# Scores of a cross attention from 16-bit halves of a scaled context and of a scaled q' instead of rounded 32-bit halves

### Which function is being tuned?

```python
q = (text_hidden @ Wq).reshape(B, T_text, N_HEADS, HEAD_DIM).transpose(0, 2, 1, 3)
k = (vision_tokens @ Wk).reshape(B, T_vis, N_KV_HEADS, HEAD_DIM).transpose(0, 2, 1, 3)
v = (vision_tokens @ Wv).reshape(B, T_vis, N_KV_HEADS, HEAD_DIM).transpose(0, 2, 1, 3)
k = jnp.repeat(k, GROUPS, axis=1)
v = jnp.repeat(v, GROUPS, axis=1)
scores = jnp.einsum('bhtd,bhsd->bhts', q, k) / scale
scores = jnp.where(mask, scores, -jnp.inf)
attn = jax.nn.softmax(scores, axis=-1)
out = jnp.einsum('bhts,bhsd->bhtd', attn, v)
return out.transpose(0, 2, 1, 3).reshape(B, T_text, N_HEADS * HEAD_DIM) @ Wo
```

### Which lines change?

The sum of the absolute values of the raw turned context gives a power of two for each row, which now scales both 16-bit halves of the turned context; ScalarE makes the high half and VectorE, no longer GpSimd, the low one. For q' VectorE reduces each task's bank to row maxima; a matmul with ones sums them over the partitions, in three groups of pairs, and six small VectorE steps make the scale of each pair. GpSimd makes the high half of q', VectorE the low one. The scale goes into the factor of the exponential and of the negated maximum. The mask's two passes move from VectorE to GpSimd, ten preparation tasks stand before the first scores instead of five, and the second row's context steps have other chunks. The mask constant changes from 2^100 to 2^60, and some semaphores in the expert ranking are merged.

```diff
-        o = r_ctx(2 * B * KB * P * 4)
-        ctxT_hi = sb("ctxT_hi", [P, B, KEYS], f32r, o)
-        ctxT_lo = sb("ctxT_lo", [P, B, KEYS], f32r, o)
+        ctxT16_hi, ctxT16_lo = [], []
+        for b in range(B):
+            o = r_ctx((2 * B + b) * KB * P * 4)
+            ctxT16_hi.append(sb(f"ctxT16_hi{b}", [P, KEYS], f16, o))
+            ctxT16_lo.append(sb(f"ctxT16_lo{b}", [P, KEYS], f16, o))
...
-        qs_hi = sb("qs_hi", [P, 2, 2 * P], f32r, o)
-        qs_lo = sb("qs_lo", [P, 2, 2 * P], f32r, o)
+        qs_hi = sb("qs_hi", [P, 2, 2 * P], f16, o)
+        qs_lo = sb("qs_lo", [P, 2, 2 * P], f16, o)
...
-        prep = [("hT", 0), ("q", 0), ("q", 1), ("qp", 0), ("qp", 1), ("q", 2), ("q", 3), ("qp", 2), ("q", 4), ("qp", 3),
+        prep = [("hT", 0), ("q", 0), ("q", 1), ("qp", 0), ("qp", 1), ("q", 2), ("q", 3), ("qp", 2), ("qp", 3), ("q", 4),
                 ("q", 5), ("qp", 4), ("q", 6), ("qp", 5), ("q", 7), ("qp", 6), ("qp", 7)]
-        AHEAD = 5
+        AHEAD = 10
+
+
+
+        Q_GROUPS, SUM_BANK = ((0, 2), (2, G), (G, PAIRS)), (0, 2, 4)
+
...
-        ROUND_AT, SPLIT_AT = [(), (36, 38, 40, 42)], [(), (37, 39, 41, 43)]
-        ABS_AT = [(), (44, 46, 48, 50)]
-        UP_AT, SPREAD_AT = (1, 51), (3, 55)
-        SCALE_AT, LOW_AT = [(5, 7, 9, 11), (56, 58, 60, 62)], [(6, 8, 10, 12), (57, 59, 61, 63)]
-
-        POWER_BANK, SCALED_BANK = (7, 5), (6, 4)
+        ABS_AT, UP_AT, SPREAD_AT = [(), (13, 17, 21, 25)], 27, (2, 29)
+        HIGH_AT, SPLIT_AT = [(), (36, 40, 44, 48)], [(), (37, 41, 45, 49)]
+        SCALE_AT, LOW_AT = [(5, 7, 9, 11), (50, 54, 58, 62)], [(6, 8, 10, 12), (51, 55, 59, 63)]
+
+        SUM_AT = (None, 8, 30)
+
+        POWER_BANK, SCALED_BANK, ABS_BANK = (7, 5), (6, 4), (1, 5)
...
-            def split_ctxT(j):
-                raw, hi, lo = ctxT_part(j)
-                pool.wait_ge(ctx_rounded, j + 1)
-                pool.tensor_tensor(lo, raw, hi.bitcast(f32), ALU.subtract).then_inc(ctx_split, 1)
-
-            def split_q(m):
+            def mask_step(b):
+                pool.wait_ge(mask_in[b], 16)
+                pool.tensor_scalar(mask_bias[:, b, :], mask_u8[b][:, :], 1.0, MASKED, ALU.subtract, ALU.mult).then_inc(mask_ready, 1)
+
+            def high_q(m):
                 if m >= 2:
                     pool.wait_ge(scores_ready, 8 * (m - 1))
                 if m < G:
                     s, v = evacuated(("qp", m))
                     pool.wait_ge(s, v)
-                src = qp[:, m * 2 * P:(m + 1) * 2 * P]
-                pool.tensor_copy(qs_hi[:, m % 2, :], src).then_inc(q_hi_ready, 1)
-                pool.wait_ge(q_hi_ready, m + 1)
-                pool.tensor_tensor(qs_lo[:, m % 2, :], src, qs_hi[:, m % 2, :].bitcast(f32), ALU.subtract).then_inc(q_split_ready, 1)
+                pool.wait_ge(q_scale_ready, group_of(m) + 1)
+                pool.tensor_scalar(qs_hi[:, m % 2, :], qp[:, m * 2 * P:(m + 1) * 2 * P], q_mul[:, m:m + 1], None, ALU.mult)\
+                    .then_inc(q_hi_ready, 1)
...
-            for j in range(2):
-                split_ctxT(j)
-            split_q(0)
-            for j in range(2, 4):
-                split_ctxT(j)
-            split_q(1)
+            mask_step(0)
+            high_q(0)
+            high_q(1)
+            mask_step(1)
 
             def body(m):
+                if m >= 1 and live(m + 1):
+                    high_q(m + 1)
                 if live(m - 1):
                     low_p16(m - 1, 2)
                     low_p16(m - 1, 3)
-                if m >= 1 and live(m + 1):
-                    split_q(m + 1)
...
+            def sum_q(n):
+
+                first, end = Q_GROUPS[n]
+                pe.wait_ge(q_top_ready, n + 1)
+                pe.wait_ge(ones_set, 1)
+                pe.matmul(bank(SUM_BANK[n], end - first), ones[:, :], q_top[:, first:end], start=True, stop=True).then_inc(q_summed, 1)
...
+                if prep[k] == ("q", 3):
+                    sum_q(0)
...
+                    pe.wait_ge(q_scale_ready, 2)
...
-                        pe.matmul(dst, qh, ctxT_hi[:, b, keys], start=True, stop=False)
-                        pe.matmul(dst, qh, ctxT_lo[:, b, keys], start=False, stop=False)
-                        mm = pe.matmul(dst, ql, ctxT_hi[:, b, keys], start=False, stop=True)
+                        pe.matmul(dst, qh, ctxT16_hi[b][:, keys], start=True, stop=False)
+                        pe.matmul(dst, qh, ctxT16_lo[b][:, keys], start=False, stop=False)
+                        mm = pe.matmul(dst, ql, ctxT16_hi[b][:, keys], start=False, stop=True)
...
+                    if 8 * m + i in SUM_AT:
+                        if 8 * m + i == SUM_AT[1]:
+
+                            s, v = evacuated(prep[13])
+                            pe.wait_ge(s, v)
+                        sum_q(SUM_AT.index(8 * m + i))
...
-            def round_ctxT(j):
-                raw, hi, lo = ctxT_part(j)
-                if j % 4 == 0:
-                    act.wait_ge(ctx_in[j // 2], 16)
-                if j == 4:
-
-                    act.wait_ge(wprime_pe, G)
-                act.activation(hi, raw, ACT.Copy).then_inc(ctx_rounded, 1)
-
             def add_abs(j):
 
                 b, n = j // 4, j % 4
                 raw, hi, lo = ctxT_part(j)
-                if n:
+                if n == 0:
+                    act.wait_ge(ctx_in[j // 2], 16)
+                else:
                     act.wait_ge(abs_ready, j)
-                act.activation(bank(POWER_BANK[b]), hi.bitcast(f32), ACT.Abs, accum_out=ctx_abs[:, b, n:n + 1]).then_inc(abs_ready, 1)
+                act.activation(bank(ABS_BANK[b]), raw, ACT.Abs, accum_out=ctx_abs[:, b, n:n + 1]).then_inc(abs_ready, 1)
+
+            def high_ctxT(j):
+                b = j // 4
+                raw, hi, lo = ctxT_part(j)
+                act.wait_ge(scale_ready, b + 1)
+                if j == 4:
+
+                    act.wait_ge(wprime_pe, G)
+                act.activation(hi, raw, ACT.Copy, scale=ctx_up[:, b:b + 1]).then_inc(ctxT_hi_ready, 1)
...
-                act.activation(part, part, ACT.Exp, bias=neg_max[:, p % 2, h:h + 1], scale=SCALE,
+                act.activation(part, part, ACT.Exp, bias=neg_max[:, p % 2, h:h + 1], scale=q_scale[:, p:p + 1],
...
-            round_ctxT(0)
-            round_ctxT(1)
+            add_abs(0)
             task_step(prep.index(("q", 0)))
-            round_ctxT(2)
-            round_ctxT(3)
+            add_abs(1)
             task_step(prep.index(("q", 1)))
-            act.wait_ge(ctx_rounded, 4)
-            for j in range(4):
-                add_abs(j)
+            add_abs(2)
+            add_abs(3)
+            task_step(prep.index(("q", 2)))
+            high_ctxT(0)
+            high_ctxT(1)
+            task_step(prep.index(("q", 3)))
+            high_ctxT(2)
+            high_ctxT(3)
+            task_step(prep.index(("q", 4)))
...
-            def mask_step(b):
-                dve.wait_ge(mask_in[b], 16)
-                dve.tensor_scalar(mask_bias[:, b, :], mask_u8[b][:, :], 1.0, MASKED, ALU.subtract, ALU.mult).then_inc(mask_ready, 1)
+            def low_ctxT(j):
+                b = j // 4
+                raw, hi, lo = ctxT_part(j)
+                dve.wait_ge(scale_ready, b + 1)
+                dve.wait_ge(ctxT_hi_ready, j + 1)
+                dve.scalar_tensor_tensor(out=lo, in0=raw, scalar=ctx_up[:, b:b + 1], in1=hi, op0=ALU.mult, op1=ALU.subtract)\
+                    .then_inc(ctxT_lo_ready, 1)
+
+            def top_q(n):
+
+                first, end = Q_GROUPS[n]
+                b = first // G
+                dve.wait_ge(q_max_ready, G if n else 2)
+                dve.wait_ge(ctx_down_ready, b + 1)
+                dve.tensor_scalar(q_top[:, first:end], q_max[:, first:end], ctx_down[:, b:b + 1], None, ALU.mult).then_inc(q_top_ready, 1)
+
+            def scale_q(n):
+                first, end = Q_GROUPS[n]
+                b, cols = first // G, slice(first, end)
+                dve.wait_ge(q_summed, n + 1)
+                dve.tensor_scalar(q_sum[:, cols], bank(SUM_BANK[n], end - first), Q_TINY, None, ALU.max).then_inc(q_steps, 1)
+                dve.wait_ge(q_steps, 3 * n + 1)
+                dve.tensor_scalar(q_exp[:, cols].bitcast(i32), q_sum[:, cols].bitcast(i32), EXP_BITS, None, ALU.bitwise_and)\
+                    .then_inc(q_steps, 1)
+                dve.wait_ge(q_steps, 3 * n + 2)
+                dve.tensor_scalar(q_up[:, cols].bitcast(i32), q_exp[:, cols].bitcast(i32), -1.0, (254 + TOP) * ONE_EXP,
+                                  ALU.mult, ALU.add).then_inc(q_steps, 1)
+                dve.tensor_scalar(q_scale[:, cols], q_exp[:, cols], SCALE * 2.0 ** -TOP, None, ALU.mult)
+                dve.tensor_scalar(q_neg[:, cols], q_exp[:, cols], -SCALE * 2.0 ** -TOP, None, ALU.mult)
+                dve.wait_ge(q_steps, 3 * n + 3)
+                dve.tensor_scalar(q_mul[:, cols], q_up[:, cols], ctx_down[:, b:b + 1], None, ALU.mult).then_inc(q_scale_ready, 1)
+
```

(115 more changed lines are left out.)

### What did one profiled run look like?

One profiled execution on the slowest core, in us unless ns is written; L12 is line 12 of the kernel. 1 busy time (PEld: TensorE's weight loads), 2 busy tenths in 40 slices (PEclk: granted clock), 3 DMA queues, 4 the chain that ended last, 5 costly groups with the idle time before them and its releaser, 6 DMA issues.

```text
span 315.3 us, 5913 instructions
## 1 busy us (share of the span) xinstructions
PE 297.9 (95%) x1936; PEld 230.4 (73%) x1936; DVE 218.5 (69%) x687; ACT 216.6 (69%) x415; POOL 188.1 (60%) x204
## 2 busy tenths in 40 slices
PE   7899999999999999799999999899999968999996
PEld 6587767777777677577776667677779846879994
DVE  4467986755866798637685884878586446987666
ACT  2717797778989769847787578689685223784642
POOL 3732687786999988995898988357865012000000
PEclk9999999999999999979999999989999988999999
DMA  7999879789999899999999968886989991000000
GB/s 239 385 411 322 151 138 183 148 168 158 154 158 178 165 169 224 188 189 178 171 176 165 218 126 171 196 104 132 154 167 139 287 373 54 0 3 0 3 17 17
DMA packets 143550, 51.83 MB, mean 164 GB/s; under 512 B 136472, under 2 KB 139296, under 8 KB 142752
## 3 DMA queue, kind: packets, MB, share of 16 engines
q1 hardware_dynamic: 143232, 51.20, 77.7%
q10 hardware_dynamic: 288, 0.26, 0.2%
HBM read 17.63 MB, written 0.26 MB: 57 GB/s over the span
## 4 chain that ended last, share of the span: by engine, by line
PE 58%; DVE 12%; POOL 12%; issue 6%; DMA 5%; ACT 5%; SPq 0%; DVEq 0%; ACTq 0%; POOLq 0%
POOL p L1007 7%; PE ps L852 6%; PE ps L1126 6%; PE ps L1150 6%; PE ps L1128 6%; PE ps L1127 6%; PE ps L1151 5%; PE ps L1152 5%; DVE scores L1378 3%; DMA pT<-p 3%; PE ps L871 3%; PE ps L1080 3%; POOL ctxT_lo L989 3%; DMA ctxT_s<-in_ctx_turned_dram 2%; PE ps L745 2%
## 5 line engine op out<-in xcount | busy, mean ns | idle before, releaser
L1007 POOL TENSOR_TENSOR p<-scores,p 128x512 f16<-128x512 f32 x128 | 146.4, 1171 | 48.7 <-ACT p L1222 48.5
L1378 DVE CUSTOM_DVE_ANT_0 scores<-ps,mask_bias,row_max 128x512 f32<-128x512 f32 x96 | 71.9, 749 | 47.6 <-PE ps L1128 44.7
L1215 ACT ACTIVATE scores<-scores,neg_max 128x1024 f32<-128x1024 f32 x64 | 73.0, 1141 | 21.4 <-DVE neg_max L1383 21.3
L1150 PE MATMUL ps<-pT,ctx_hi 128*128 128x256 f16 x256 | 71.8, 280 | 2.4 <-DMA pT<-p 2.3
L1151 PE MATMUL ps<-pT,ctx_hi 128*128 128x256 f16 x256 | 70.7, 276 | 0.0
L1152 PE MATMUL ps<-pT,ctx_lo 128*128 128x256 f16 x256 | 70.7, 276 | 0.0
L1222 ACT ACTIVATE p<-scores 128x1024 f16<-128x1024 f32 x64 | 67.5, 1054 | 2.6 <-DMA pT<-p 1.2
L1126 PE MATMUL ps<-ctxT_hi,qs_hi 128*128 128x512 f32 x128 | 63.5, 496 | 3.1 <-DVE row_max L1378 1.9
L1128 PE MATMUL ps<-ctxT_hi,qs_lo 128*128 128x512 f32 x128 | 51.2, 400 | 0.0
L1127 PE MATMUL ps<-ctxT_lo,qs_hi 128*128 128x512 f32 x128 | 50.9, 398 | 0.0
L1150 PEld LDWEIGHTS ps<-pT,ctx_hi 128*128 128x128 f16 x256 | 25.2, 98 | 34.7 <-issue 30.7
(11 more groups left out here) (168 smaller groups left out, 491.1 us busy)
## 6 DMA issues: line engine op xcount, KB each, us to landing
wq_s<-in_L_xattn_Wq_dram SPq DMA_DIRECT2D x4, 512.0 KB, 9.8
ctxT_s<-in_ctx_turned_dram SPq DMA_DIRECT2D x2, 1024.0 KB, 10.4
ctx_s<-in_ctx_dram SPq DMA_DIRECT2D x2, 1024.0 KB, 12.9
wo_s<-in_L_xattn_Wo_dram SPq DMA_DIRECT2D x2, 1024.0 KB, 15.8
pT<-p SPq DMA_TRANSPOSE x128, 3.3
gu_b<-_L_ffn_gate_up_proj_dram SPq DMA_DIRECT2D x4, 512.0 KB, 6.8
gu_a<-_L_ffn_gate_up_proj_dram SPq DMA_DIRECT2D x3, 512.0 KB, 4.1
down_b__114<-in_L_ffn_down_proj_dram SPq DMA_DIRECT2D x6, 256.0 KB, 8.1
```

Of the source, the lines that this page charges most:

```text
L1007: last = pool.tensor_tensor(p16[:, q, 1, keys], scores[:, q // 2, q % 2 * QUARTER:(q % 2 + 1) * QUARTER][:, keys], p16[:, q, 0, keys], ALU ...
L1150: pe.matmul(u_bank, ch, hi, start=(kb == 0), stop=False)
L1215: act.activation(part, part, ACT.Exp, bias=neg_max[:, p % 2, h:h + 1], scale=SCALE, accum_out=row_sum[:, p % 2, q:q + 1]).then_inc(exps, 1)
L1378: dve.tensor_tensor_reduce(scores[:, h, keys], bank(i % 2), mask_bias[:, b, keys], 1.0, row_max[:, par, i - 1:i] if i % 4 else -MASKED, AL ...
```

### How fast was the old version?

| what | value |
|---|---|
| median of three runs | 315.92 us |
| profiled execution, time and span | 317.0 us, 315.3 us |
| granted TensorE clock, mean | 0.984 of full speed |
| busy: TensorE, VectorE, ScalarE, GpSimd | 95%, 69%, 69%, 60% |
| chain of waits by engine | PE 58%, DVE 12%, POOL 12%, DMA 5%, ACT 5% |
| low halves of the exponentials, GpSimd, x128 | 146.4 us, 1171 ns each |
| score matmuls (three lines), x384 | 496, 398 and 400 ns as recorded, overlapping |
| transposes by DMA, x128 | 3.3 us from issue to landing (median) |

### Did it help?

The kernel now needs 3.3% more time.

The changed kernel took 325.09 us (median of five, 323.33 to 326.17) beside 314.71 us for the kernel before on the same chip: a ratio of 1.0333, 95% interval 1.0286 to 1.0381. It is slower, and outside the range that was forecast. The profiled execution after was its fastest (323.33 us, span 321.6 us), that of before was slower than each of its five (317.0 us, span 315.3 us; the five took 313.52 to 316.1), so the two traces differ by 6.3 us where the medians differ by 10.4.

The account below looks back on a forecast made before the run. The prediction took TensorE to set the pace once the pairs run, and VectorE to bound the first two pairs. Its terms, -2 - 5 + 4 = -3 us from 315.9, led to 312.7 us, range 307.5 to 318.5.

Parts of the forecast that it names:

- cheaper matmuls: Score matmuls: 16-bit scores save 0.003 to 0.012 us each, over 384 of them about 2 us.
- a relieved GpSimd: Chain from about 75 to 110 us: context splitting leaves GpSimd for VectorE and part of a transpose wait goes; 5 us gained.
- the term for the start: First two pairs, bound by VectorE: scores from about 21 us, drains from about 24; about 4 us lost.
- The forecast's own slower alternative: Late drains cost 7 us, transposes hold the middle, only 3 us come back: 320 us; slower was given 0.23.
- the copies of two more preparation tasks: At the start, VectorE copies two more tasks, each a 0.75 us copy with a reduction of about 0.7 us.
- The gains of 7 us: The forecast's savings: 2 us from 16-bit score matmuls and 5 us from the GpSimd stretch of the chain.

### Why was the prediction wrong?

The forecast was 312.7 us, faster: 2 us from cheaper matmuls and 5 us from a relieved GpSimd, less 4 us at the start (from 315.9 us these terms give 312.9). The measured time was 325.09 us, and the step that failed is the term for the start.

**The start, forecast at 4 us, cost 12.8 us.** VectorE began the low half of the first pair's context product at 73.03 us, where the kernel before had it at 60.22 us. The forecast had drains (the VectorE passes that take the scores out of their banks and so free them) from about 24 us; they began at 28.88 us. With the mask on VectorE alone they began at 24.23 us, so the count of VectorE's own steps ahead of the first drain had been right, and the mask's new place was what it missed. Its price for late drains was too low as well: even then the first pair was 7.8 us late, not 4. The forecast's own slower alternative, late drains that cost 7 us and 320 us in all, also fell short.

**The main cause, about half of the loss: the mask's passes on GpSimd stop VectorE.** The forecast did not mention the move of the mask from VectorE to GpSimd: in its sum the move stood at nothing, without a reason. On GpSimd one pass takes 7.1 us, where VectorE needs 1.2 us. While it ran, several of VectorE's steps that read only SBUF stood still: 2.02 us for a product on two columns that takes 0.22 us alone, 4.12 us for a part of the low context that takes 0.74 us alone. By this the first pass held up VectorE's program by 1.25 us and the second by 3.4 us more, which together are the 4.65 us by which the drains were late against the kernel with the mask on VectorE. Nobody waited for the mask itself: the first pass ended at 17.73 us, long before the first drain, and the second serves the second row; nor did it hold up GpSimd, whose next step waited 1.59 us for VectorE. TensorE then waited 4.87 us for a drain and came back at the lower of its two clock levels (0.43 us for a score matmul, 0.22 us later; granted clock 0.81 from 29 to 42 us, that of before 1.00). With the mask on VectorE again, and nothing else, the kernel took 319.79 us and the ratio to before fell from 1.0333 to 1.0154. The lower clock did not go with the mask: with the mask on VectorE the granted clock was 0.94 from 29 to 42 us, but 0.82 from 42 to 56.8 us, where the changed kernel had 0.88.

The Trainium skill, "SBUF — State Buffer", section "Who interferes with whom", says that VectorE's second pair of SBUF ports is GpSimd's only one, that a VectorE instruction in a two-port mode, or with two SBUF inputs against a GpSimd instruction that reads SBUF, and a GpSimd instruction exclude each other, and that the later one waits until the first is done. The trace agrees for the first pass: the diagonal and the two-column product end within 0.1 us of it. The reductions and copies of that time, which read PSUM, keep their 0.7 us. For the second pass it fits less well: the stalled context part ended 2.05 us before the recorded end of the pass (26.63 and 28.68 us), and the next one took its usual 0.74 us from 27.82 us on. Which of the two is off, the recorded end or the waiting for the whole pass, no run here shows.

**The second cause: finding the power of q'** (the power of two by which q' is scaled before it is split into 16-bit halves). With the mask on VectorE, leaving out the row maxima (a constant in their place) brought 319.79 us to 318.07; leaving out the scaled maxima, sums and small steps too brought 313.54 us (ratios 1.0154, 1.0109, 0.9942 to the kernel before). The forecast had listed these steps, but only as work ahead of the first scores. They come again in chunks 7 to 9, where VectorE holds the chain; there the scaled maxima alone took 1.09 us beside a GpSimd pass instead of 0.22 us, and with the mask on VectorE ScalarE still waited 3.0 us behind them for its next part of the context. The part of the row maxima (1.7 us) is within the spread of the runs; that of the rest is clear.

**The ten tasks ahead were harmless where they were tried.** The forecast counted the copies of two more preparation tasks into the lost start. With the mask on VectorE and the power of q' left out, five tasks ahead instead of ten brought the drains 2.3 us sooner (19.22 instead of 21.52 us), and the kernel took 315.59 us instead of 313.54. So in that kernel the earlier drains won nothing.

**The gains of 7 us are not shown.** From the first pair's context product to the end 6.5 us were won back between the two traces, where 2 + 5 had been forecast. But the trace of before is of a run of 317.0 us, slower than the five it is measured by, with a granted clock of 0.91 from 120 to 140 and from 200 to 220 us, where that of after was 1.00. By the medians the loss is 10.4 us, so that only about 2.4 us of the 12.8 came back (an estimate, since the 12.8 us are known from one run of each kernel). Of the 6.5 us, 1.7 lie behind the last pair's context product (its low half begins at 252.5 us before and at 260.5 after), so behind the score matmuls. In one stretch of each trace three score matmuls took 0.65 instead of 0.69 us: 0.013 us for each, just over the 0.003 to 0.012 us that were given to them; for all 384 that would be 5 us, more than the medians show. How the gain divides between the matmuls and the relieved GpSimd was not tried.

**What stays open.** The parts add up to a little more than the loss: without the mask on GpSimd and without the power of q' the kernel is 0.6% faster than before. A kernel that keeps the power but finds it off VectorE's full stretch was not tried, nor were the second row's new chunks, nor what the lower clock costs in the first 57 us.

### What carries over to other kernels?

Moving elementwise work from VectorE to GpSimd may be no relief if VectorE has work on SBUF at that time: price the pass by GpSimd's own duration (7.1 us here, for 1.2 us saved), and then ask which VectorE instructions stand still beside it. A chain of tiny steps is to be priced at every place where it recurs, and at each by what the engine does there: the six small steps of 0.15 to 0.22 us cost little on an idle engine and put 0.7 us on the chain where that engine holds it. And read what was won from several runs of each kernel, not from one trace of each: here the two traces put it at 6.5 us, and the medians at about 2.4.

### What had not been expected of the hardware

- A pass over 2048 bytes a partition into 16-bit floats took 7.1 us on GpSimd and 1.22 us on VectorE. A product of 256 columns with a per-partition factor took GpSimd 0.97 us (mean); the cast of the same columns in the kernel before took 0.40 us.
- A VectorE instruction on two columns took 2.02 us beside a running GpSimd pass and 0.22 us without; steps on one column (ctx_max, ctx_exp) took 0.15 us beside the same pass.
- With a per-partition factor in place of a constant the exponential of 1024 columns took 1.233 us instead of 1.141 us. The Trainium skill, "ScalarE: Activation LUTs", section "What ACT_TABLE_LOAD costs", puts about 93 ns on each per-partition operand of an activation; the rows show 92 ns.
